# The reciprocal root of the layer norms' variances: ScalarE's Ln and Exp with one Newton step, in place of a bit seed with three steps

## The edit

Each root now asks ScalarE for its seed. VectorE writes var + eps and raises `root_asked`; ScalarE takes the logarithm and then the exponential of -0.5 times it, with a wait on `root_logged` between them; VectorE waits for `root_given` and takes one Newton step. Where the steps were spread over several blocks, the one step and the offsets have a block each. ScalarE's five roots stand at fixed places of its program: ahead of the first weight casts; ahead of the second swap of the prologue; at the end of block (0, 2) of the group `norm`; at the end of block (0, 1) of the group `last`; and in the tail, behind the turned `v` of batch 0 and ahead of the modulation of the last two row tiles of batch 1.

```diff
--- before.py
+++ after.py
@@ -40,8 +40,6 @@
 ROPE_SCALE = SM ** 0.5
 EPS = 1e-5
 MASKED = -3.0e38
-RSQRT_SEED = float(0x5F3759DF)
-RSQRT_STEPS = 3
 WINDOW = 128
 THETA = 10000.0
 
@@ -155,7 +153,6 @@
         mv = sb("mv", [P, TILES, 2])
         rstd = sb("rstd", [P, TILES])
         nwt = sb("nwt", [P, 2, TILES])
-        nwi = sb("nwi", [P, TILES], I32)
         nmr = sb("nmr", [P, TILES])
 
 
@@ -245,6 +242,7 @@
         y_ready, y_used, yo_ready = sem("y_ready"), sem("y_used"), sem("yo_ready")
         link_seen, pool_seen, route_chain = sem("link_seen"), sem("pool_seen"), sem("route_chain")
         stored = [sem(f"stored{t}") for t in range(QB)]
+        root_asked, root_logged, root_given = sem("root_asked"), sem("root_logged"), sem("root_given")
         bank_seen, stats_ready, stats_seen = sem("bank_seen"), sem("stats_ready"), sem("stats_seen")
 
 
@@ -801,6 +799,12 @@
                         nc.scalar.activation(xn[:, t, :], acc[:, i, :], ACT.Identity, bias=nmr[:, i:i + 1],
                                              scale=rstd[:, i:i + 1]).then_inc(n_ready, 1)
 
+                def root(lo, hi, n):
+                    act.wait_ge(root_asked, n)
+                    nc.scalar.activation(rstd[:, lo:hi], nwt[:, 1, lo:hi], ACT.Ln).then_inc(root_logged, 1)
+                    act.wait_ge(root_logged, n)
+                    nc.scalar.activation(rstd[:, lo:hi], rstd[:, lo:hi], ACT.Exp, scale=-0.5).then_inc(root_given, 1)
+
                 def leads(b):
                     act.wait_ge(lead_ready, b + 1)
                     nc.scalar.activation(share[:, :, 1], lead[:, :], ACT.Exp).then_inc(e_ready, 1)
@@ -813,6 +817,8 @@
                 for j in range(2):
                     act.wait_ge(mod_rows_ready, j + 1)
                     nc.scalar.copy(mod_rows[:, j, :], p_t[:, j, :]).then_inc(mod_kept, 1)
+                root(0, QB, 1)
+
                 def first_modulate(k):
 
                     act.wait_ge(mod_copied, 2)
@@ -848,6 +854,8 @@
                 for piece in qkv_hi[3:]:
                     weight_hi(piece)
                 for i in range(6):
+                    if i == 1:
+                        root(QB, 2 * QB, 2)
                     if i < 5:
                         n = KT + i
                         swap_halves(n, i, i % 2, ring[n % 2])
@@ -924,6 +932,10 @@
                                 next_weights(G, b, r, last)
                             if kind == "ln":
                                 rows_hi(spare_freed, spare_at(f"L{PAIR + b}{r}"), r, b, r)
+                            if kind == "norm" and (b, r) == (0, 2):
+                                root(PAIR * QB, TILES, 3)
+                            if last and (b, r) == (0, 1):
+                                root(0, PAIR * QB, 4)
                             if kind == "norm" and b == 1 and r > 1:
                                 normalise(PAIR * QB + 2 * r - 4)
                                 normalise(PAIR * QB + 2 * r - 3)
@@ -947,6 +959,8 @@
                     if b < B - 1:
                         modulate_x1(b + 1, range(2))
                     turned_v_hi(b)
+                    if b == 0:
+                        root(PAIR * QB, TILES, 5)
                     if b < B - 1:
                         modulate_x1(b + 1, range(2, KT))
                         rows2_hi(b + 1)
@@ -998,24 +1012,23 @@
 
                 def rsqrt_seed(lo, hi):
 
-                    a, y = nwt[:, 0, lo:hi], rstd[:, lo:hi]
-                    link(nc.vector.tensor_scalar(a, mv[:, lo:hi, 1], EPS, None, ALU.add))
-                    link(nc.vector.tensor_scalar(nwi[:, lo:hi], a.bitcast(I32), 1, None, ALU.arith_shift_right))
-                    link(nc.vector.tensor_scalar(a, a, -0.5, None, ALU.mult), wait=False)
-                    link(nc.vector.tensor_scalar(y.bitcast(I32), nwi[:, lo:hi], -1.0, RSQRT_SEED, ALU.mult, ALU.add))
-
-                def rsqrt_step(lo, hi):
+                    a = nwt[:, 0, lo:hi]
+                    link(nc.vector.tensor_scalar(nwt[:, 1, lo:hi], mv[:, lo:hi, 1], EPS, None, ALU.add))
+                    dve.sem_inc(root_asked, 1)
+                    link(nc.vector.tensor_scalar(a, nwt[:, 1, lo:hi], -0.5, None, ALU.mult))
+
+                def rsqrt_step(lo, hi, n):
 
                     a, b2, y = nwt[:, 0, lo:hi], nwt[:, 1, lo:hi], rstd[:, lo:hi]
+                    dve.wait_ge(root_given, n)
                     link(nc.vector.tensor_tensor(b2, y, y, ALU.mult))
                     link(nc.vector.tensor_tensor(b2, b2, a, ALU.mult))
                     link(nc.vector.scalar_tensor_tensor(out=y, in0=b2, scalar=1.5, in1=y, op0=ALU.add, op1=ALU.mult))
 
-                def rsqrt(lo, hi):
+                def rsqrt(lo, hi, n):
 
                     rsqrt_seed(lo, hi)
-                    for _ in range(RSQRT_STEPS):
-                        rsqrt_step(lo, hi)
+                    rsqrt_step(lo, hi, n)
 
                 def offsets(lo, hi, ready=norm_ready):
                     nc.vector.scalar_tensor_tensor(out=nmr[:, lo:hi], in0=mv[:, lo:hi, 0], scalar=-1.0, in1=rstd[:, lo:hi],
@@ -1199,7 +1212,7 @@
 
                 def layer_norm(b):
                     row_stats(b * QB, (b + 1) * QB)
-                    rsqrt(b * QB, (b + 1) * QB)
+                    rsqrt(b * QB, (b + 1) * QB, 1)
                     for t in range(b * QB, (b + 1) * QB):
                         normalise(t)
 
@@ -1228,9 +1241,9 @@
                     rotate_cos(n, i, i % 2, ring[n % 2])
                     if i == 0:
                         rsqrt_seed(QB, 2 * QB)
-                    elif i < 4:
-                        rsqrt_step(QB, 2 * QB)
-                    if i == 3:
+                    if i == 1:
+                        rsqrt_step(QB, 2 * QB, 2)
+                    if i == 2:
                         offsets(QB, 2 * QB)
                     rotate_sum(n, i, i % 2)
                 n = KT + 5
@@ -1343,16 +1356,16 @@
                                 aggregate(PAIR * QB, TILES)
                             if kind == "norm" and (b, r) == (0, 1):
                                 rsqrt_seed(PAIR * QB, TILES)
-                            if kind == "norm" and (b, r) in ((0, 2), (0, 3), (1, 0)):
-                                rsqrt_step(PAIR * QB, TILES)
-                            if kind == "norm" and (b, r) == (1, 1):
+                            if kind == "norm" and (b, r) == (0, 3):
+                                rsqrt_step(PAIR * QB, TILES, 3)
+                            if kind == "norm" and (b, r) == (1, 0):
                                 offsets(PAIR * QB, TILES)
                             if last and b == 0:
                                 if r == 0:
                                     aggregate(0, PAIR * QB, x1=True)
                                     rsqrt_seed(0, PAIR * QB)
-                                else:
-                                    rsqrt_step(0, PAIR * QB)
+                                if r == 2:
+                                    rsqrt_step(0, PAIR * QB, 4)
                                 if r == QB - 1:
                                     offsets(0, PAIR * QB, nmr_ready)
                             if kind == "ln":
@@ -1369,7 +1382,7 @@
                     turned_v_lo(b)
                     if b == 0:
                         aggregate(PAIR * QB, TILES, x1=True)
-                        rsqrt(PAIR * QB, TILES)
+                        rsqrt(PAIR * QB, TILES, 5)
                         offsets(PAIR * QB, TILES, nmr_ready)
                     if b < B - 1:
                         rows2_lo(b + 1)
```

## What the kernel has to compute

```python
def _layernorm(x, axis=-1, eps=1e-05):
    m = jnp.mean(x, axis=axis, keepdims=True)
    v = jnp.var(x, axis=axis, keepdims=True)
    return (x - m) / jnp.sqrt(v + eps)

h = _layernorm(x, axis=-1) * (1 + ca) + sa
x = x + ga * _L0_attn_ref(h, L0_attn_wq, L0_attn_wk, L0_attn_wv, L0_attn_wo)
h = _layernorm(x, axis=-1) * (1 + cb) + sb
x = x + gb * _L0_ffn_ref(h, L0_ffn_W_base, L0_ffn_b_base, L0_ffn_W_router, L0_ffn_A, L0_ffn_B)
```

## Where the time went without the edit

| | before |
|---|---|
| time, median of 3 runs | 1477.04 us (1476.80 to 1477.24) |
| profiled execution: time / span | 1474.42 us / 1472.7 us |
| granted TensorE clock (mean) | 0.997 of full speed |
| TensorE busy | 1431.1 us, 97% |
| VectorE busy | 1054.6 us, 72% |
| ScalarE busy | 801.7 us, 54% |
| GpSimd busy | 740.3 us, 50% |
| chain that ended last, by engine | PE 72%, DVE 9%, ACT 7%, POOL 6%, issue 5%, DMA 1% |

### Profiler output for the unedited kernel

One profiled execution on the slowest core, in us unless ns is written; L12 is line 12 of the kernel. 1 busy time (PEld: TensorE's weight loads), 2 busy tenths in 40 slices (PEclk: granted clock), 3 DMA queues, 4 the chain that ended last, 5 costly groups with the idle time before them and its releaser, 6 DMA issues.

```text
span 1472.7 us, 22421 instructions
## 1 busy us (share of the span) xinstructions
PE 1431.1 (97%) x7364; PEld 1182.9 (80%) x7364; DVE 1054.6 (72%) x1770; ACT 801.7 (54%) x2120; POOL 740.3 (50%) x646
## 2 busy tenths in 40 slices
PE   6899999999999999999999999999999999998998
PEld 4688888888888888878888888888888888877787
DVE  6787677677677777767777776777776777877764
ACT  3555555555555555566555555555555555555441
POOL 4555645555455645556554554545455554543021
PEclk9999999999999999999999999999999999999999
DMA  9401010101001010100201010100101010100011
GB/s 352 160 1 44 30 43 28 43 28 41 30 0 43 29 44 29 43 30 30 78 24 43 30 44 28 43 28 4 58 10 43 28 43 29 44 1 1 1 58 58
DMA packets 48751, 64.25 MB, mean 44 GB/s; under 512 B 5790, under 2 KB 22302, under 8 KB 48684
## 3 DMA queue, kind: packets, MB, share of 16 engines
q1 hardware_dynamic: 48684, 63.41, 13.2%
HBM read 59.21 MB, written 4.19 MB: 43 GB/s over the span
## 4 chain that ended last, share of the span: by engine, by line
PE 72%; DVE 9%; ACT 7%; POOL 6%; issue 5%; DMA 1%; SPq 0%; DVEq 0%; POOLq 0%; ACTq 0%
PE rings L437 27%; PE p_w L647 18%; PE p_s L444 11%; PE p_o L623 5%; PE p_o L632 3%; POOL kT_lo L1395 3%; PE p_t L475 3%; ACT p_s L744 2%; POOL swap L1391 2%; DVE p_s L1055 1%; DVE nmax L1057 1%; ACT swap L731 1%; ACT swap L730 1%; PE rings L588 1%; PE rings L569 1%
## 5 line engine op out<-in xcount | busy, mean ns | idle before, releaser
L437 PE MATMUL rings<-hT,wq_s_hi 128*128 128x512 f32 x1024 | 324.7, 394 | 2.3 <-DVE rot L1041 1.4
L1391 POOL TENSOR_TENSOR swap<-swap,tab 128x512 f32<-128x512 f32 x129 | 167.6, 1299 | 254.0 <-ACT swap L731 254.0
L744 ACT ACTIVATE p_s<-p_s,nmax 128x128 f32<-128x128 f32 x512 | 174.8, 342 | 166.8 <-DVE nmax L1057 166.8
L1046 DVE TENSOR_TENSOR rot<-rot,swap 128x512 f32<-128x512 f32 x160 | 180.7, 1129 | 62.0 <-POOL swap L1391 56.3
L437 PEld LDWEIGHTS rings<-hT,wq_s_hi 128*128 128x128 f32 x1024 | 188.5, 189 | 38.2 <-DVE rot L1041 1.8
L647 PE MATMUL p_w<-wo_s_hi,oT_hi 128*128 128x512 f32 x512 | 212.2, 415 | 4.2 <-DVE oT_lo L1198 2.4
L647 PE MATMUL p_w<-wo_s_hi,oT_lo 128*128 128x512 f32 x512 | 201.4, 393 | 0.0
L647 PE MATMUL p_w<-wo_s_lo,oT_hi 128*128 128x512 f32 x512 | 200.4, 391 | 0.0
L437 PE MATMUL rings<-hT,wq_s_lo 128*128 128x512 f32 x512 | 200.2, 391 | 0.0
L735 ACT CAST q_hi<-rot 128x512 fp32r<-128x512 f32 x128 | 79.6, 622 | 198.2 <-DVE rot L1046 197.5
L1041 DVE TENSOR_TENSOR rot<-rings,tab 128x512 f32<-128x512 f32 x160 | 110.5, 690 | 65.8 <-ACT swap L731 64.0
(11 more groups left out here) (226 smaller groups left out, 3226.8 us busy)
## 6 DMA issues: line engine op xcount, KB each, us to landing
wq_in<-in_L_attn_wq SPq DMA_DIRECT2D x16, 1024.0 KB, 5.5
wo_in<-in_L_attn_wo SPq DMA_DIRECT2D x16, 1024.0 KB, 5.2
acc<-in_L_attn_x SPq DMA_DIRECT2D x7, 1024.0 KB, 9.8
wm<-in_L_wmod SPq DMA_DIRECT2D x6, 1024.0 KB, 13.7
wk_in<-in_L_attn_wk SPq DMA_DIRECT2D x16, 256.0 KB, 5.8
wv_in<-in_L_attn_wv SPq DMA_DIRECT2D x16, 256.0 KB, 6.2
out<-rot SPq DMA_DIRECT2D x8, 256.0 KB, 2.0
out<-yo SPq DMA_DIRECT2D x8, 256.0 KB, 2.0
```

The source lines that it names most:

```text
L437: mm = pe.matmul(dst[:, :], lhs, hT[b_next][rhs][:, k, :], start=(at == 0), stop=(at == MM - 1))
L744: nc.scalar.activation(p_s[:, h, 0:P], p_s[:, h, 0:P], ACT.Exp, bias=nmax[:, h:h + 1], accum_out=rsum[:, h:h + 1]).then_inc(exped, 1)
L1046: nc.vector.tensor_tensor(rot[par][:, :], rot[par][:, :], swap[par][:, :], ALU.add).then_inc(rope_sum, 1)
L1391: nc.gpsimd.tensor_tensor(swap[par][:, :], swap[par][:, :], sin, ALU.mult).then_inc(sin_done, 1)
```

## Expected

Matmuls on TensorE (busy 97%) bound the middle; in head and tail the root stands in the last-ending chain. Terms +0.5, 0, 0 and +1.1 made +1.6 us, lowered to +1.2: 1478.2 us, range 1475.0 to 1482.0.

## Measured

The edit hardly moved the run time (+0.25%).

| | after | ratio to before |
|---|---|---|
| time, median of 22 runs | 1479.34 us (1476.97 to 1482.85) | 1.0025, 95% interval 1.0018 to 1.0032 |
| before, median of 22 runs | 1476.74 us (1472.38 to 1478.93) | |
| profiled execution after: time / span | 1481.57 us / 1479.9 us | |

What follows compares the result with a forecast made beforehand.

Steps and rivals of the forecast that it cites:

- Two loads for each root, none in the loops: At all five roots: logarithm and exponential sit in different tables, costing two loads, about 3 us of ScalarE per root.
- strongest way to be slower: Loads recurring inside group loops, or mid-kernel roots delaying a block's exponentials: five or six 1 us delays, 1483; slower 0.28.
- The first root: Head: the root's chain goes from 2.4 us to 2.9 us with the second load in it, so +0.5.
- The second root: Prologue: two steps fewer on VectorE, but the rotation's second swap comes 1.5 us later: 0.
- The third and fourth roots: Mid-kernel: ScalarE idle about 2.4 us, root takes 3.0, VectorE saves 1 us: 0 in sum, at most 1 either way.
- The last root: Tail: 2.9 us instead of 2.5; ScalarE waits with work behind it, VectorE's last low half at 1409.0, so +1.1.
- The sum: Whole kernel: +0.5 + 0 + 0 + 1.1 = +1.6 us, lowered to +1.2 for VectorE's lighter load.

## Looking back

### Why the prediction was partly right

**The main cause.** The change made the kernel 0.25% slower (1.0018 to 1.0032), and the cause is the table loads that the logarithm brought. Each of the five roots pays two loads of 1283 ns on ScalarE, and the second stands in the chain, between logarithm and exponential. With the logarithm replaced by an exponential, so that the roots had other values, the loads went and all waits and places stayed, the kernel took 1472.75 us against 1479.34 us, and was 0.22% faster than before. The new root would thus have been worth about 3 us without its loads. That it is the second load that costs is read from the trace: in the head, the prologue and the tail the first is over before ScalarE's wait for the variances ends (in the tail at 1402.85 us, with the logarithm at 1407.19). At the third and fourth root both loads take ScalarE's time, and no run tells them apart.

**Two loads for each root, none in the loops: right.** The trace after has 11 loads in all, ten of them the roots'. The forecast's strongest way to be slower, loads that come again in each turn of the loops, did not happen. The Trainium skill, "ScalarE: Activation LUTs", section "Table sets: the hidden batching unit", says that a logarithm and then an exponential need one load, since a set with both exists. In this trace each pair took two. By that rule each root would have only its first load; the estimate for the time is then the 1472.75 us measured without loads, or a little more. The rule is about what a set can hold; which set gets loaded is to be read from the trace.

**The first root, forecast at +0.5 us with nothing behind it: the step that failed.** Its own chain grew by only 0.23 us (2.69 instead of 2.46), and the head's normalisations began 0.18 us later. But by that the last of the four began at 17.86 us, just after GpSimd had begun to split weights at 17.74; before, it began at 17.68, ahead of GpSimd's start at 17.80. It took 1.49 us instead of 0.54. Then a subtraction met GpSimd again and took 1.38 us instead of 0.68. The statistics of the next batch started 1.83 us late (28.35 against 26.52), and the first scores 1.88 us late. With only the first root as before, the first scores were 0.46 us late, 0.36 of it the execution's own; with only the second root as before, they were 2.15 us late. So the new first root is enough for the delay. With GpSimd's first split held back and the second root as before, both operations had their old durations and the first scores were 0.01 us off, with the new first root in place. So 0.2 us of the root's own became 1.9 us by meetings of VectorE with GpSimd. It is the order of the starts that decides who pays: before, VectorE began first both times, and GpSimd's two operations took 1.55 and 1.73 us where after they take 1.32 and 1.28. The Trainium skill, "SBUF — State Buffer", section "Who interferes with whom", says of a VectorE operation in a 2-port mode that whoever issues first gets the pair of ports shared with GpSimd for the whole instruction, and the other is blocked. The trace agrees in kind: the one operation went from 0.54 to 1.49 us. That it ran in such a mode no run here shows.

**The second root, forecast at 0: right by itself, wrong as a term that stands alone.** With the first root as before, it held ScalarE's second swap until 32.52 us and made the key projection 0.9 us late beyond the execution's own 0.36 us, and 0.8 us of it was made good by the scores, on the way where VectorE has two steps fewer. But its hold hangs on when VectorE asks. With GpSimd's split alone held back, the request itself met GpSimd (1.15 us for an operation of 0.16 us), and the prologue was as late as in the changed kernel. Neither holding GpSimd's split back nor undoing the second root alone moved the first scores (1.88 and 2.15 us late); both together did.

**The third and fourth roots, forecast at 0 in sum: nearly right.** The stretch with the third root's steps took 12.12 us instead of 12.96, so 0.85 us came back, where up to 1 us either way had been allowed. It took 12.09 to 12.12 us in all six traces with this root and its loads, and 11.51 without loads. The stretch with the fourth root, from the matmul at 1300.00 us of before to that at 1345.08, can be compared where the clock was full: 45.20 us with GpSimd's split held back and 45.25 with the first root as before, against 45.08 before, so it cost 0.1 to 0.2 us. No run undid these two, so that both are read from traces alone.

**The last root, forecast at 0.4 us longer and +1.1 us in sum: right.** The root took 2.71 us instead of 2.50, ScalarE's high halves came 1 us late for VectorE, and the way to the next turned `v` took 8.86 us instead of 7.44. The root's own part was forecast too long (0.2 us came, not 0.4), and ScalarE's delay behind it made the most of the sum. With this root as before the way took 7.44 us and the kernel 1477.35 us. What makes the order on ScalarE dear is the load in it: without loads the way took 7.61 us with the same wait in the same place.

**The sum.** Forecast were +1.2 us and 1478.2 us, from a median before of 1477.04 us; the ratio gives +3.7 us, and the median was 1479.34 us. The time lies in the range of 1475 to 1482 us, and slower is what was forecast, but the sum's size of under 0.2% is not what came. The missing term is the head and prologue, 1.9 us where 0.5 stood; that the 0.85 us of the third root came back against it, where 0 stood, was luck. Head 1.9, tail 1.4 and 0.85 back make 2.5 us. The granted clock may add up to 0.6 us by the means of many executions (0.9953 against 0.9957), a difference within their noise, and 0.6 us or more of the 3.7 stay unaccounted; the interval is 2.7 to 4.7 us.

### What to carry to other kernels

A second activation function cost table loads here, and it is the load between two dependent functions that counts most: the one ahead of the first hid in a wait at three of five roots, the one behind it at none. Weigh that 1.3 us against the chain that it replaces; here the eight operations of 0.2 us that VectorE lost made 1.6 us, and two functions of 0.2 us with a load between them 1.7, with handovers on top: the root became 0.2 us longer, and without the loads it would have been 1.1 us shorter (1.40 us against 2.46 in the head). And a shift of 0.2 us in a chain on VectorE is not worth 0.2 us where GpSimd starts work nearby: look at what each later start runs into, and undo suspects in pairs when two delays stand side by side.

### What the runs showed of the hardware

- An operation on 128x4 elements takes 0.16 us on VectorE, and up to 1.3 us when it begins while a 128x512 operation of GpSimd runs; a normalisation of 128x512 went from 0.54 to 1.49 us. Neither was changed, only its start against GpSimd's. In the eight traces every operation of a root that took over 0.3 us had begun within a GpSimd operation and ended 0.01 to 0.03 us behind that one's end. In the changed kernel, for one, GpSimd's row ends at 37.77 us and VectorE's at 37.79:

```profile
36.47 1.30 POOL L1408 TENSOR_TENSOR q_lo<-rot,q_hi 128x512 fp32r<-128x512 f32 x1
```

```profile
36.57 1.22 DVE L1025 TENSOR_TENSOR nwt<-nwt 128x4 f32<-128x4 f32 x1
```

- ScalarE began a table load ahead of the wait of the function that needs it: in the tail the load ran from 1401.57 to 1402.85 us and the function at 1407.19.
- Stretches of TensorE at the lower clock level fell in different places in single executions of the same work: at 1300 to 1330 us the changed kernel was granted 0.94, the kernel before, the one without loads and two of those with loads 1.00. In single traces this made 3.7 us of a difference of 7.2 us, and in the means of 22 and 35 executions 0.6 us at most, within their noise. What starts such a stretch was not tested.
